# First layer without its loop, value products four heads behind throughout, projections one or two heads later

### What is the reference?

```python
x = L0_attn_x                                  # [8, 256, 256]
xn = _layernorm(x)
s = _L0_attn_ref(xn, Wq, Wk, Wv, Wo)           # 16 heads of 16, causal softmax, then @ Wo.T
g = _silu(_L0_ffn_ref(xn, W1, W2, W3))         # silu(xn @ W1.T) * (xn @ W3.T), fwht, @ W2.T
x = x + s * g
xn = _layernorm(x)
s = _L1_attn_ref(xn, w_qkv, w_o)               # 16 heads of 128
g = _silu(_L1_ffn_ref(xn, router_w, ...))      # 32 experts, 8 a token, and a shared one
x = x + s * g
```

### What does the change do?

The loop is replaced by a Python loop that writes all eight batches out. `values_at` gives the value products of heads 12 to 15 of the batch before one each to steps 0 to 3, and heads 0 to 3 two each to steps 6 and 7. The rings `eThi` and `eTlo` have eight places instead of four. On TensorE the query and key projections move from steps 4 and 6 to 5 and 7, the turning of the context from 8 to 9, the output projection from 10 to 12 and the value projection from 12 to 14; ScalarE's and VectorE's evictions, GpSimd's residual and the store of x2 move with them. VectorE takes the context (`finish` part 2) at step 4 instead of 3 and `next_stats` at step 15 instead of 14, that of the last but one batch in the first draining step.

```diff
-    def __init__(self, half, off):
-        self.half, self.off = half, off
-        self.par = off % 2
-        self.n = 2 * half + off
-        self.uses = half + off // 2 + 1
+    def __init__(self, n):
+        self.n = n
+        self.par = n % 2
+        self.uses = n // 2 + 1
...
+    TURNED = 8
...
-    eThi = sb("eThi", [P, 4, 384], F16)
-    eTlo = sb("eTlo", [P, 4, 384], F16)
+    eThi = sb("eThi", [P, TURNED, 384], F16)
+    eTlo = sb("eTlo", [P, TURNED, 384], F16)
...
-        prepare(Batch(0, 0))
-        batch(Batch(0, 0), Batch(0, 1), None)
-        with eng.Fori(0, (NB - 2) // 2) as i:
-            batch(Batch(i, 1), Batch(i, 2), Batch(i, 0))
-            batch(Batch(i, 2), Batch(i, 3), Batch(i, 1))
-        batch(Batch(NB // 2 - 1, 1), None, Batch(NB // 2 - 1, 0))
+        prepare(Batch(0))
+        for n in range(NB):
+            batch(Batch(n), Batch(n + 1) if n + 1 < NB else None, Batch(n - 1) if n > 0 else None)
         for h in range(8):
-            step(h, None, None, Batch(NB // 2 - 1, 1))
+            step(h, None, None, Batch(NB - 1))
...
-        if h < 3:
-            return [(before, k) for k in ((12, 13), (14,), (15,))[h]] if before is not None else []
-        if h < 5 or b is None:
+        if h < 4:
+            return [(before, 12 + h)] if before is not None else []
+        if h < 6 or b is None:
             return []
-        return [(b, k) for k in ((0, 1) if h == 5 else (h - 4,))]
+        return [(b, k) for k in ((0, 1) if h == 6 else (2, 3) if h == 7 else (h - 4,))]
...
# SyncE
-            if before is not None and at(h, b, 12, 7):
+            if before is not None and at(h, b, 14, 7):
                 store_x2(before)
...
# TensorE
-                part = (slice(None), h % 4, slice(j * P, (j + 1) * P))
+                part = (slice(None), h % TURNED, slice(j * P, (j + 1) * P))
...
-            if a is not None and h in (4, 6):
-                proj_qk(a, (4, 6).index(h))
-            if before is not None and at(h, b, 8, 4):
+            if a is not None and h in (5, 7):
+                proj_qk(a, (5, 7).index(h))
+            if before is not None and at(h, b, 9, 4):
                 context_turn(before, b, a)
-            if before is not None and at(h, b, 10, 5):
+            if before is not None and at(h, b, 12, 5):
                 out_proj(before)
-            if a is not None and h == 12:
+            if a is not None and h == 14:
                 proj_v(a)
...
# ScalarE
-            wait(act, pv_ok, 16 * b.n + h - 3)
-            act.activation(eThi[:, h % 4], psT[h % 2][:, 0:384], ACT.Copy, scale=TOP).then_inc(eThi_ok, 1)
+            wait(act, pv_ok, 16 * b.n + h - TURNED + 1)
+            act.activation(eThi[:, h % TURNED], psT[h % 2][:, 0:384], ACT.Copy, scale=TOP).then_inc(eThi_ok, 1)
...
-                if a is not None and h in (5, 7):
-                    qk_hi(a, (5, 7).index(h))
-                if a is not None and h == 13:
+                if a is not None and h in (6, 8):
+                    qk_hi(a, (6, 8).index(h))
+                if a is not None and h == 15:
                     v_hi(a)
...
-            if before is not None and at(h, b, 9, 4):
+            if before is not None and at(h, b, 10, 4):
                 finish(before, 1)
...
# VectorE (qk_lo and v_lo move as on ScalarE)
-            if before is not None and h == 3:
+            if before is not None and at(h, b, 4, 3):
                 finish(before, 2)
-            if before is not None and at(h, b, 9, 4):
+            if before is not None and at(h, b, 10, 4):
                 finish(before, 3)
-            if before is not None and at(h, b, 11, 6):
+            if before is not None and at(h, b, 13, 6):
                 finish(before, 4)
-            if b is not None and before is not None and h == 14:
+            if b is not None and before is not None and b.n < NB - 1 and h == 15:
                 next_stats(before)
+            if b is None and h == 0:
+                next_stats(before.back(1))
...
# GpSimd
-            if before is not None and at(h, b, 12, 7):
+            if before is not None and at(h, b, 14, 7):
                 residual(before)
```

More of the change, by code:

```diff
@@ L22 @@
 class Batch:
-    def __init__(self, half, off):
-        self.half, self.off = half, off
-        self.par = off % 2
-        self.n = 2 * half + off
-        self.uses = half + off // 2 + 1
+    def __init__(self, n):
+        self.n = n
+        self.par = n % 2
+        self.uses = n // 2 + 1
     def back(self, k):
-        return Batch(self.half, self.off - k)
+        return Batch(self.n - k)
 def wait(eng, sem, value):
@@ L135, in layer0 @@
     pair = lambda z, i: z[:, 2 * i:2 * i + 2].rearrange("p c d -> p (c d)")
-    first_batch = lambda b: isinstance(b.n, int) and b.n == 0
+    first_batch = lambda b: b.n == 0
     project_out = lambda a, i: psG if i == 1 and first_batch(a) else psM
@@ L174, in values_at @@
     def values_at(h, b, before):
-        if h < 3:
-            return [(before, k) for k in ((12, 13), (14,), (15,))[h]] if before is not None else []
-        if h < 5 or b is None:
+        if h < 4:
+            return [(before, 12 + h)] if before is not None else []
+        if h < 6 or b is None:
             return []
-        return [(b, k) for k in ((0, 1) if h == 5 else (h - 4,))]
+        return [(b, k) for k in ((0, 1) if h == 6 else (2, 3) if h == 7 else (h - 4,))]
     def of_batch(buf, b):
-        tiles = buf[:].rearrange("p (b t) d -> p b (t d)", t=2)
-        return tiles[:, b.n] if isinstance(b.n, int) else tiles[:, bass.ds(b.n, 1)].rearrange("p o n -> p (o n)")
+        return buf[:].rearrange("p (b t) d -> p b (t d)", t=2)[:, b.n]
     def load_stack(eng, a, m, i):
@@ L199, in _ @@
     def _(sp):
-        def value(z):
-            return z if isinstance(z, int) else sp.snap(z)
         def to_scratch(a):
-            done = value(a.n + 1)
             for m in range(2):
-                wait(sp, stacked[m], value(192 * (a.n - 1)))
+                wait(sp, stacked[m], 192 * (a.n - 1))
                 sp.sem_inc(wait_done, 1)
             for i in range(2):
-                sp.wait_ge(plo_ok[i], done)
+                sp.wait_ge(plo_ok[i], a.n + 1)
                 sp.dma_start(qk_dram[a.par, i].rearrange("a m p s -> p (a m) s"), ch[i][:].rearrange("p a m s -> p (a m) s").bitcast(F32)).then_inc(stored[i][a.par], 16)
         def load_half(a, m):
-            in_scratch = value(16 * a.uses)
-            wait(sp, scores_ok, value(16 * (a.n - 1) + 8 * (m + 1)))
+            wait(sp, scores_ok, 16 * (a.n - 1) + 8 * (m + 1))
             sp.sem_inc(wait_done, 1)
             for i in range(2):
-                sp.wait_ge(stored[i][a.par], in_scratch)
+                sp.wait_ge(stored[i][a.par], 16 * a.uses)
                 load_stack(sp, a, m, i)
@@ L229, in store_x2 @@
         def store_x2(b):
-            done = b.n + 1 if isinstance(b.n, int) else sp.snap(b.n + 1)
-            sp.wait_ge(x2_ok, done)
+            sp.wait_ge(x2_ok, b.n + 1)
             sp.sem_inc(wait_done, 1)
@@ L324, in proj_v @@
                 pe.wait_ge(wlo_pool, VO_LO)
-            elif isinstance(a.n, int) and a.n == 1:
+            elif a.n == 1:
                 pe.wait_ge(plo_ok[1], 2)
@@ L650, in eT_lo @@
             dve.wait_ge(eThi_ok, 16 * b.n + h + 1)
-            dve.scalar_tensor_tensor(eTlo[:, h % 4], psT[h % 2][:, 0:384], TOP, eThi[:, h % 4], ALU.mult, ALU.subtract).then_inc(eTlo_ok, 1)
+            dve.scalar_tensor_tensor(eTlo[:, h % TURNED], psT[h % 2][:, 0:384], TOP, eThi[:, h % TURNED], ALU.mult, ALU.subtract).then_inc(eTlo_ok, 1)
         def gate(b, j):
@@ L705, in next_stats @@
             dve.sem_inc(wait_done, 1)
-            dst = t["stats1"][:].rearrange("p (b t) s -> p b (t s)", t=2)
-            dst = dst[:, b.n] if isinstance(b.n, int) else dst[:, bass.ds(b.n, 1)].rearrange("p o s -> p (o s)")
+            dst = of_batch(t["stats1"], b)
             for i in range(2):
@@ L724, in step @@
                         x_lo(a)
-                    if h in (5, 7):
-                        qk_lo(a, (5, 7).index(h))
-                    if h == 13:
+                    if h in (6, 8):
+                        qk_lo(a, (6, 8).index(h))
+                    if h == 15:
                         v_lo(a)
```

### What does the profiler show before the change?

The page is one execution under the profiler, slowest core; times in us unless marked ns, Lnnn a source line. Parts: engine busy times, 40 slices in busy tenths (PEclk is TensorE's granted clock), DMA queues, the critical chain, the costliest instruction groups (busy, mean ns, idle before and its releaser), DMA issues. The chain is left out here.

```text
span 1267.3 us, 27823 instructions
## 1 busy us (share of the span) xinstructions
PE 1148.8 (91%) x8702; PEld 1041.5 (82%) x8703; DVE 928.5 (73%) x2158; ACT 771.6 (61%) x2217; POOL 601.3 (47%) x482
## 2 busy tenths in 40 slices
PE   4999988898993697999999996999999999999996
PEld 3888988898892475999999985888888888888885
DVE  7677666667674786677777765888778778777886
ACT  4666656656662355444444435787777778777784
POOL 4112112111112233666666633777778868876631
PEclk7999999999995798999999998999999999999999
DMA  9312221221304902566666694533333332322301
GB/s 246 101 43 77 68 67 53 76 69 43 92 10 170 353 9 82 168 178 179 177 177 176 176 142 101 137 55 69 43 57 71 56 43 36 43 40 39 49 18 42
DMA packets 96954, 121.44 MB, mean 96 GB/s; under 512 B 14416, under 2 KB 84688, under 8 KB 96848
## 3 DMA queue, kind: packets, MB, share of 16 engines
q1 hardware_dynamic: 68192, 77.20, 18.7%
q0 software_dynamic: 26112, 40.39, 18.0%
q10 hardware_dynamic: 2544, 2.49, 0.7%
HBM read 84.12 MB, written 35.91 MB: 95 GB/s over the span
## 5 line engine op out<-in xcount | busy, mean ns | idle before, releaser
L1520 POOL DMA_INDIRECT x<-y_scratch,slots x128 | 217.6, 1700 | 30.8 <-issue 26.6
L1300 POOL DMA_INDIRECT xg<-xn_scratch,ids x160 | 152.8, 955 | 107.3 <-DVE hid_r L1365 93.6
L758 POOL TENSOR_TENSOR hlo<-hid,hhi 128x256 fp32r<-128x256 f32 x64 | 46.9, 733 | 277.2 <-ACT hhi L490 277.2
L1322 PE MATMUL psGr<-xT,wgu 128*128 128x128 f32 x1280 | 172.7, 278 | 3.0 <-issue 2.1
L1322 PEld LDWEIGHTS psGr<-xT,wgu 128*128 128x128 f32 x1280 | 156.8, 193 | 6.0 <-issue 3.2
L1627 ACT ACTIVATE e<-psS,negmax 128x256 f32<-128x256 f32 x256 | 117.8, 473 | 41.7 <-DVE negmax L1699 41.6
L1515 POOL TENSOR_TENSOR vals_lo<-vals,vals_hi 128x512 fp32r<-128x512 f32 x62 | 95.3, 1537 | 80.6 <-ACT vals_hi L1653 80.5
L473 ACT ACTIVATE raw_gate_or_e<-psS,negmax 128x128 f32<-128x128 f32 x128 | 47.1, 368 | 127.6 <-DVE negmax L647 127.6
L1699 DVE TENSOR_REDUCE negmax<-psS 128x2 f32<-128x512 f32 x128 | 87.9, 690 | 43.6 <-PE psS L796 42.0
L1342 ACT ACTIVATE xT<-psXr 128x256 f32<-128x256 f32 x160 | 61.3, 383 | 71.0 <-PE psXr L1313 70.8
L1347 ACT ACTIVATE sil_r<-psGr 128x128 f32<-128x128 f32 x160 | 44.3, 277 | 90.0 <-PE psGr L1322 84.8
(11 more groups left out here) (301 smaller groups left out, 4079.2 us busy)
## 6 DMA issues: line engine op xcount, KB each, us to landing
y_scratch<-y SPq DMA_DIRECT2D x160, 128.0 KB
expert_w<-in_experts SPq DMA_DIRECT2D x4, 3072.0 KB, 24.6
scratch_or_raw<-in_heads SPq DMA_DIRECT2D x16, 512.0 KB, 3.5
q_stack<-qk_scratch SPq DMA_DIRECT2D x96, 64.0 KB, 2.4
k_stack<-qk_scratch SPq DMA_DIRECT2D x90, 64.0 KB, 2.3
qk_scratch<-qch SPq DMA_DIRECT2D x8, 512.0 KB, 3.3
qk_scratch<-kch SPq DMA_DIRECT2D x8, 512.0 KB, 3.2
xg<-xn_scratch,ids POOLq DMA_INDIRECT x160, 3.1
```

The source lines that it names most:

```text
L1300: pool.indirect_dma_start(xg[:, n % RING], None, routed["xn_dram"], bass.IndirectOffsetOnAxis(ap=ids[:, n:n + 1], axis=0)).then_inc(gather ...
L1322: m = pe.matmul(psG[b.k % 2][:, P * j:P * (j + 1)], wgu[:, b.k % 2, 256 * c + P * j:256 * c + P * (j + 1)], xT[:, b.k % 2, c * P:(c + 1) * ...
L1520: pool.indirect_dma_start(f[:, tile], None, routed["y_dram"], bass.IndirectOffsetOnAxis(ap=routed["slots"][:, tile, k:k + 1], axis=0), com ...
```

### How fast was the old version?

| what | value |
|---|---|
| time, median of 3 runs | 1272.26 us |
| the profiled execution's own time | 1269.15 us |
| its span | 1267.3 us |
| PE, PEld busy | 1148.8 us (91%), 1041.5 us (82%) |
| DVE, ACT, POOL busy | 928.5 us (73%), 771.6 us (61%), 601.3 us (47%) |
| mean granted clock | 0.962 |

### What was expected?

TensorE was taken to bound the first layer; 5.5 (lag) + 10.0 (projections) + 9.7 (loop) = 25 us off 1272.3 gave 1247 us, range 1235 to 1262, from an upper bound of 31.8 us.

### Faster or slower?

The kernel now needs 1.6% less time.

| | before | after |
|---|---|---|
| median of 4 runs | 1272.78 us | 1252.49 us (1251.44 to 1253.06) |
| ratio, 95% interval | | 0.9842 (0.9825 to 0.9858) |
| the profiled execution's own time, its span | 1269.15, 1267.3 us | 1253.06, 1251.3 us |
| mean granted clock | 0.962 | 0.964 |

What follows compares the result with a forecast made beforehand.

Steps and rivals of the forecast that it cites:

- The projections moved by one or two heads: First layer, TensorE: waits for xlo (5.9 us) and cxlo (5.2 us) ahead of the projections go; nine tenths of 11.1, 10.0 us.
- The lag of four heads: First layer, around a batch's start: TensorE's 11.0 us of waits for eTlo lose their reason; half counted, 5.5 us.
- the row maxima: At a batch's start, VectorE busy 2.79 of 3 us: TensorE freed from eTlo may run into these; half of 11.0 us taken.
- The loop's ends: First-layer loop: TensorE stops of 4.1 and 2.9 us and 2.7 us of low clock go, all 9.7 us gained.
- the later layers stay as they were: Layers after the first: the prediction had them stay, with no time gained or lost there.
- The way to the other side: Eight straight batches fetched once each bring TensorE stops like the 4.1 us one, VectorE returning the gain: about 1280 us; slower 0.05.

### Why the prediction came out right, and which term of it was off

The forecast was 1247 us with a range of 1235 to 1262; the kernel took 1252.49 us. The forecast gain of 25 us came out as 20.3 us. The waits that it named were the right ones. That the first layer alone came close to its sum is in part luck, as one term was too small and another more than twice too large.

**Main cause: the schedule, not the loop.** TensorE bounds the first layer, and in each batch it waited for four evictions of VectorE that came one step too late: 0.94 and 1.41 us for eTlo (low part of the turned exponentials), 0.99 for xlo (low part of the next batch's input), 0.77 for cxlo (low part of the context). With all steps moved and the rings at eight places as in the change and the loop kept, the kernel was 18.1 us faster than before (ratio 0.9862, 0.9843 to 0.9880); with the loop alone written out and every step left, 1.8 us faster (0.9987, 0.9977 to 0.9997).

**The projections moved by one or two heads, forecast at 10.0 us.** The step said that nine tenths of 11.1 us of waits for xlo and cxlo would come back. They did, and more: moving the projections, with the evictions and stores that follow them, in the kernel written out made the first layer 12.6 us shorter (367.1 to 354.5 us) with the old lag, and 13.7 us shorter (361.8 to 348.1) with the new one. This is the largest part of the gain. With the old lag a middle batch became 1.4 us shorter (44.1 to 42.7), less than the 1.7 us of its two waits, as new ones of 0.24 and 0.32 us came; five middle batches make 7.0 of the 12.6 us. The rest lies at the layer's start and end, where for one a wait of 1.34 us before a transposition fell to 0.30 us; the forecast had counted waits from 48 to 380 us, and no sum of the rest was made.

**The lag of four heads, forecast at 5.5 us, half of its 11.0 us of waits.** The size was met: the first layer became 5.3 us shorter with the old projections and 6.4 us with the new. Of this, five middle batches made only 2.2 and 4.6 us (0.4 and 0.9 a batch, of 2.3 us of waits for eTlo in each). The reason given was that VectorE, busy 2.79 of 3 us at a batch's start, would hold TensorE back there, by the row maxima. It does, but by another product: the kernel after waits 5.9 us for hid, the hidden layer's product on VectorE. With 0.74 us of VectorE's statistics for the second layer taken away from that place and nothing else changed, the 0.76 us wait of each batch was gone and the kernel took 1250.11 us, another 2.4 us less (beside other runs of before; its first layer is 2.0 us shorter).

**The loop's ends, forecast at 9.7 us: the term that was mis-sized.** It added up both stops, 4.1 and 2.9 us, and 2.7 us of work lost at a lower clock behind them, and took all of it for gain. With the layer written out and nothing else changed, the first layer became only 4.1 us shorter, and the time 1.8 us. Two things were missed.
- A stop on the engine that sets the pace is time in which the others catch up. In the trace before, the two eTlo waits of the batch behind a loop end were together 0.15 instead of 2.35 us. Two batches with a loop end took 90.4 and 91.4 us against 88.4 without, so the ends cost 5.0 us. The trace of before already showed this.
- The forecast had the later layers stay as they were. But writing out VectorE's program made a later loop slower that the change doesn't touch. A turn of the second layer's expert loop went from 12.55 to 12.8 us in every kernel whose first layer was written out on VectorE too, 19 turns, 4.8 us; with the first layer written out on all engines but VectorE it was 12.55 us again and the kernel took 1250.38 us, 2.1 us less than the one after (these two ran beside different runs of before). In the slow turns VectorE's first copy takes 0.64 us instead of 0.43. Whether the place or the length of the program does this, and how, is not settled.

The sum for the first layer alone was nearly met: 25.2 us forecast, 23.1 measured. It was met because the projections brought 2.6 us more than forecast and the lag 0.9 more, against 5.6 less from the loop's ends. The expert loop then took back some 5 us in the traces. The 20.3 us between the medians is 2 us more than 23.1 - 4.8; no run shows why, but the runs of before alone spread from 1268.5 to 1277.7 us.

**The way to the other side, stops in straight code.** The forecast priced it at 1280 us. Its words, four added batch bodies with two stops of 4.1 us each, make 33 us; the 8 us of its sum are two stops in all. It didn't happen: with eight batches written out, the list of waits from 48 to 360 us has no matmul that waited for "issue", and of weight loads none above 0.6 us. The Trainium skill, in "Runtime: NRT & Kernel Launch", section "Instruction fetch mechanics", says that straight code is fetched ahead in blocks while the engine runs, and that a taken branch whose target lies outside what is held forces a fetch first. The traces agree on the first layer: stops of 2.9 and 4.1 us at the two ends where the loop goes round again, none where it is left, and none in the same code written out. That a fetch is what TensorE stood for is not shown. The section also says that kernels prefer full unrolling where possible; here the measurement restricts that, as unrolling paid 1.8 us and, on VectorE, cost more later than it brought.

Not tried: rings of four places with the new lag, so what the eight places bring by themselves is open.

### What carries over to other kernels?

Before counting a stop of the pacing engine as gain, look at the next waits behind it: if they are shorter there than elsewhere, that much of the stop was already paid for; compare the time of a whole period with and without it. Where a short wait for an eviction recurs in every round of a pipeline, moving the consumer by one step is worth most of its length where the producer has slack (here 1.4 of 1.7 us a batch), and less where the producer is busy nine tenths of the time (0.4 to 0.9 of 2.3 us). After unrolling one loop, measure the turns of the others too, and try it engine by engine.

### What did the runs show of the hardware?

- VectorE's later loop turned slower when the loop of its earlier program was written out: 12.8 instead of 12.55 us a turn, with the first VectorE copy of a turn at 0.64 instead of 0.43 us, in five kernels of five with VectorE's first layer written out and in none of three with its loop. Whether the length of the earlier program or the place of the later loop does it is not shown.
- A loop end stopped TensorE for 2.9 to 4.1 us where all engines kept the loop, at the two ends where it goes round again; granted clocks of 0.50 and 0.60 stood in the 3 us windows behind, 0.65 to 0.78 with the new schedule. VectorE's loop end alone, with the others written out, left no such stop on TensorE.
- At 0.50 TensorE runs at 1.2 of its 2.4 GHz. The Trainium skill, in "TensorE: Matmul & The Clock Gate", section "The HAM clock gate", says that the slow rate is the state of rest and that activity lifts it; the windows agree, with 1.00 up to the stop, 0.50 or 0.60 after it and 1.00 again 3 to 6 us later, and 1.00 throughout at the same places where the loop was written out.
